# Setup of a fused attention and FFN kernel: constants on VectorE and GpSimd, the first key transfers on ScalarE's queue, the bias sum ahead of the rounding

### What does this kernel compute?

```python
x = x + attn(layernorm(x), Wc_down, Wq_up, Wkv_up, Wc_proj)
x = x + ffn(layernorm(x), ternary_weight, bias, act_scale)

def attn(x, Wc_down, Wq_up, Wkv_up, Wc_proj):
    latent = x @ Wc_down                           # 128 -> 64
    q = (latent @ Wq_up).reshape(16, 512, 16, 8)
    kv = latent @ Wkv_up                           # 64 -> 16
    k, v = kv[..., :8], kv[..., 8:]
    att = einsum('bthd,bsd->bhts', q, k) / sqrt(8)
    att = softmax(where(causal, att, -inf))
    return einsum('bhts,bsd->bthd', att, v).reshape(16, 512, 128) @ Wc_proj

def ffn(x, ternary_weight, bias, act_scale):
    scale = maximum(act_scale, 1e-5)
    x_dq = clip(round(x / scale), -127, 127) * scale
    return einsum('bsi,oi->bso', x_dq, ternary_weight - 1.0) + bias
```

### What was edited?

Three things are moved. GpSimd no longer builds `one_hot`, `above` and the constant rows of `k_rows`; it builds one 32x32 triangle `tri`, and VectorE makes the first two by copies from `ident_b` and `tri`, ahead of its first statistics, while the row memsets and those of `v_ones` come after the statistics (slot 3 of the first turn, which is turn -1). ScalarE issues the six key transfers of batch 0, right after its q1 copy, and SyncE issues only that batch's queries; the constants of ring 0 are moved first, those of rings 1 and 2 after these queries, and TensorE's waits for them are placed at the start of slot 0 of turns 1 to 3. In every turn from turn 3 on, GpSimd computes `x1b` (x1 plus bias) ahead of the rounding of z in slot 7, and no longer after the causal mask of slot 8.

```diff
@@ -272,10 +274,25 @@
         def on(it, stage):
             return stage(it) if isinstance(it, int) else True
 
+        def move_keys(eng, it, ring):
+            wait(eng, kf_done, it + 1)
+            eng.dma_start(k_rows[ring][0:KQ, :], kf[:, :]).then_inc(k_moved, 16)
+            eng.dma_start(k_max[ring][0:KQ, :, 0:PAIR],
+                          kf[:, :].rearrange("p (n t) -> p n t", n=NPAIR)[:, :, 0:PAIR]).then_inc(k_moved, 16)
+            for n in range(0, NPAIR, 2):
+                width = 2 * PAIR * (n + 2)
+                eng.dma_start(k_max[ring][0:KQ, n:n + 2, PAIR:PAIR + width],
+                              kf[:, 0:width].rearrange("p (n t) -> p n t", n=1).broadcast_to([KQ, 2, width])).then_inc(k_moved, 16)
+
         block = ctx.enter_context(nc.Block())
 
         @block.sync
         def _(sp):
+            def move_constants(n):
+                sp.dma_start(q_rows[n][R_MASK:R_MASK + PAIR],
+                             one_hot[:, :].rearrange("p (h t) -> p h t", h=1).broadcast_to([PAIR, H, T])).then_inc(hot_moved, 16)
+                sp.dma_start(k_max[n][R_MASK:R_MASK + PAIR], above[:, :, :]).then_inc(hot_moved, 16)
+
             def move_maxima(b, p, ring):
                 wait(sp, m_split, (2 * b + p + 1) * N_SPLIT)
                 for n in range(PARTS):
@@ -291,16 +308,6 @@
 
             def turn(it, ring):
                 q, m, b, c = (on(it, s) for s in (has_q, has_m, has_b, has_c))
-                if isinstance(it, int) and it == 0:
-                    sp.wait_ge(pool_set, HOT_SET)
-                    for n in range(RING):
-                        sp.dma_start(q_rows[n][R_MASK:R_MASK + PAIR],
-                                     one_hot[:, :].rearrange("p (h t) -> p h t", h=1).broadcast_to([PAIR, H, T])).then_inc(hot_moved, 16)
-                    sp.wait_ge(pool_set, ABOVE_SET)
-                    for n in range(RING):
-                        sp.dma_start(k_max[n][R_MASK:R_MASK + PAIR], above[:, :, :]).then_inc(hot_moved, 16)
-                    sp.wait_ge(pool_set, POOL_SET)
-                    sp.wait_ge(hot_moved, 16 * N_HOT)
                 if b:
                     move_maxima(it - 2, 1, (ring - 2) % RING)
                 if q:
@@ -309,17 +316,17 @@
                     apart(sp, it)
                     wait(sp, max_ready, (it - 2) * NSTEP)
                     apart(sp, it)
-                    wait(sp, kf_done, it + 1)
-                    sp.dma_start(k_rows[ring][0:KQ, :], kf[:, :]).then_inc(k_moved, 16)
-                    sp.dma_start(k_max[ring][0:KQ, :, 0:PAIR],
-                                 kf[:, :].rearrange("p (n t) -> p n t", n=NPAIR)[:, :, 0:PAIR]).then_inc(k_moved, 16)
-                    for n in range(0, NPAIR, 2):
-                        width = 2 * PAIR * (n + 2)
-                        sp.dma_start(k_max[ring][0:KQ, n:n + 2, PAIR:PAIR + width],
-                                     kf[:, 0:width].rearrange("p (n t) -> p n t", n=1).broadcast_to([KQ, 2, width])).then_inc(k_moved, 16)
+                    if isinstance(it, int) and it < RING:
+
+                        sp.wait_ge(rows_set, 3 * (it + 1))
+                    if not isinstance(it, int) or it > 0:
+                        move_keys(sp, it, ring)
                     move_queries(it, ring, q1, 0, q1_done)
                     move_queries(it, ring, q2, 1, q2_done)
                     move_queries(it, ring, q3, 2, q3_done)
+                if isinstance(it, int) and it == 0:
+                    for n in range(1, RING):
+                        move_constants(n)
                 if on(it, has_load):
 
                     wait(sp, ln1_stats, (it + 2) * NT)
@@ -341,6 +348,8 @@
                         sp.dma_start(group_tokens(out[it - 3], a), group(o_sb, a)).then_inc(o_stored, 16)
 
             sp.dma_start(xa[:, 0], tokens(x[0])).then_inc(x_loaded, 16)
+            sp.wait_ge(const_set, N_CONST)
+            move_constants(0)
 
             sp.sem_inc(o_stored, 16 * N_GROUPS)
             run_turns(sp, turn)
@@ -437,6 +446,12 @@
                         steps = scores(it - 2, rb, UNITS - B_FROM + slot)
                     if slot >= B_FROM and m:
                         steps = scores(it - 1, rm, slot - B_FROM)
+                    if slot == 0 and isinstance(it, int) and it == 1:
+                        pe.wait_ge(w_loaded, 16 * N_WEIGHTS)
+                        pe.wait_ge(act_set, 2 + PARTS * PARTS + 2)
+                    if slot == 0 and isinstance(it, int) and 1 <= it <= RING:
+                        pe.wait_ge(hot_moved, 16 * N_HOT * (1 if it == 1 else RING))
+                        pe.wait_ge(rows_set, 3 * it)
                     next(steps, None)
                     next(steps, None)
                     if m:
@@ -498,11 +513,6 @@
                             s = pe.matmul(aux_ps[:, 16 * n:16 * n + 16], k_r[64:KV, 128 * n:128 * n + 128],
                                           ident[64:KV, 64:KV], start=True, stop=True)
                         s.then_inc(aux_filled, 1)
-                    if slot == 0 and isinstance(it, int) and it == 1:
-                        pe.wait_ge(w_loaded, 16 * N_WEIGHTS)
-                        pe.wait_ge(act_set, 2 + PARTS * PARTS + 2)
-                        pe.wait_ge(hot_moved, 16 * N_HOT)
-                        pe.wait_ge(pool_set, POOL_SET)
                     if m:
                         maxima(it - 1, rm, 4 * slot + 3)
 
@@ -583,6 +593,10 @@
                         wait(act, aux_filled, aux_use(it, "Qq") + 1)
                         wait(act, q_moved, it * 16 * PARTS * PARTS)
                         act.copy(places(q1[:, :]), by_place(aux_ps[:, :])).then_inc(q1_done, 1)
+                    if slot == 2 and isinstance(it, int) and it == 0:
+
+                        act.wait_ge(rows_set, 3)
+                        move_keys(act, it, ring)
                     if slot == 9 and isinstance(it, int) and it == 0:
                         act.wait_ge(pe_set, 3)
                         act.copy(wt_T[:, :], pv_ps[:, 0:64].bitcast(BF16)).then_inc(act_set, 1)
@@ -594,13 +608,34 @@
 
         @block.vector
         def _(dve):
-            for n in range(RING):
-                dve.memset(v_ones[n][:, :, :, :], 0.0).then_inc(dve_set, 1)
-            dve.wait_ge(dve_set, RING)
-            for n in range(RING):
-                for e in range(2):
-                    dve.memset(v_ones[n][:, :, e, 16 * e + D:16 * e + 2 * D], 1.0).then_inc(dve_set, 1)
-            dve.wait_ge(dve_set, 3 * RING)
+            dve.memset(above[:, :, :], 0.0).then_inc(const_set, 1)
+            dve.wait_ge(const_set, 1)
+            dve.wait_ge(pool_set, POOL_SET)
+
+            dve.tensor_copy(one_hot[:, :].rearrange("p (a g b) -> p a g b", a=TQ, b=PAIR // TQ),
+                            ident_b[0:PAIR, 0:PAIR].rearrange("p (g b a) -> p a g b", g=1, a=TQ).broadcast_to(
+                                [PAIR, TQ, T // PAIR, PAIR // TQ])).then_inc(const_set, 1)
+            mask = tri[:, :].rearrange("p (n c) -> p n c", n=1)
+            step = PITCH + 2 * PAIR
+            dve.tensor_copy(above[:, :, 0:PAIR], mask.broadcast_to([PAIR, NPAIR, PAIR])).then_inc(const_set, 1)
+            dve.tensor_copy(above[:, :, :].rearrange("p n c -> p (n c)")[:, 2 * PAIR:2 * PAIR + (NPAIR - 1) * step].rearrange(
+                "p (n c) -> p n c", c=step)[:, :, 0:PAIR], mask.broadcast_to([PAIR, NPAIR - 1, PAIR])).then_inc(const_set, 1)
+            dve.tensor_copy(above[:, NPAIR - 1, PITCH - PAIR:PITCH], tri[:, :]).then_inc(const_set, 1)
+
+            def set_up_rows():
+                for n in range(RING):
+
+                    dve.memset(k_rows[n][64:96, :], 0.0).then_inc(rows_set, 1)
+                    dve.memset(k_rows[n][96:128, :], 1.0).then_inc(rows_set, 1)
+                    dve.wait_ge(rows_set, 3 * n + 2)
+                    dve.memset(k_rows[n][96:R_M, :], 0.0).then_inc(rows_set, 1)
+                for n in range(RING):
+                    dve.memset(v_ones[n][:, :, :, :], 0.0).then_inc(dve_set, 1)
+                dve.wait_ge(dve_set, RING)
+                for n in range(RING):
+                    for e in range(2):
+                        dve.memset(v_ones[n][:, :, e, 16 * e + D:16 * e + 2 * D], 1.0).then_inc(dve_set, 1)
+                dve.wait_ge(dve_set, 3 * RING)
 
             def stats(src, st, tiles, signal):
                 for n in tiles:
@@ -681,6 +716,8 @@
                         dve.tensor_tensor(places(q_r[:, :]), by_place(aux_ps[:, :]), places(q1[:, :]),
                                           ALU.subtract).then_inc(aux_free, 1)
 
+                    if isinstance(it, int) and it == FIRST_TURN and at == (3, 1):
+                        set_up_rows()
                     if isinstance(it, int) and it == FIRST_TURN and at == (8, 0):
                         dve.wait_ge(w_loaded, 16 * N_WEIGHTS)
                         dve.tensor_scalar(scale_sb[:, 1:2], scale_sb[:, 0:1], EPS, None, ALU.max).then_inc(dve_set, 1)
```

(39 more changed lines are left out.)

### Where does the old version spend its time?

The page is one execution under the profiler, slowest core; times in us unless marked ns, Lnnn a source line. Parts: engine busy times, 40 slices in busy tenths (PEclk is TensorE's granted clock), DMA queues, the critical chain, the costliest instruction groups (busy, mean ns, idle before and its releaser), DMA issues.

```text
span 697.3 us, 16263 instructions
## 1 busy us (share of the span) xinstructions
PE 602.0 (86%) x4808; PEld 326.0 (47%) x4808; DVE 494.3 (71%) x1245; ACT 444.7 (64%) x894; POOL 468.5 (67%) x657
## 2 busy tenths in 40 slices
PE   1458999898997999998898989899999999998851
PEld 1224455555454555555454545455555555454330
DVE  3157867787786778787687878787979887888122
ACT  2202767776757677776568677777768686767641
POOL 7421766768687576768576776767687876757642
PEclk9995999999999999999999999999999999999985
DMA  7323040404122141404112131404131212200100
GB/s 158 86 60 103 7 124 3 128 18 111 36 67 78 20 115 22 122 20 116 34 50 80 32 114 23 124 17 116 30 101 45 71 55 48 73 17 17 33 16 15
DMA packets 83914, 43.72 MB, mean 63 GB/s; under 512 B 30672, under 2 KB 83728, under 8 KB 83728
## 3 DMA queue, kind: packets, MB, share of 16 engines
q1 hardware_dynamic: 82752, 42.34, 23.3%
q10 hardware_dynamic: 1072, 0.27, 0.2%
HBM read 8.66 MB, written 4.19 MB: 18 GB/s over the span
## 4 chain that ended last, share of the span: by engine, by line
PE 41%; POOL 16%; ACT 15%; issue 11%; SPq 9%; DVE 4%; DMA 3%; ACTq 0%; POOLq 0%; DVEq 0%
PE pv_ps L402 13%; PE max_ps L427 10%; ACT probs L538 9%; POOL probs L815 7%; PE score_ps L380 6%; SPq L290 4%; DMA q_rows<-m_parts 3%; POOL ln L784 2%; ACT z L564 2%; SPq L318 2%; PE score_ps L383 2%; PE aux_ps L473 2%; PE aux_ps L462 2%; PE aux_ps L411 1%; PE score_ps L387 1%
## 5 line engine op out<-in xcount | busy, mean ns | idle before, releaser
L625 DVE TENSOR_REDUCE neg_max<-max_ps 128x1 f32<-128x352 f32 (+15 forms) x768 | 376.2, 525 | 139.8 <-PE max_ps L427 138.5
L538 ACT ACTIVATE probs<-score_ps 128x512 f32<-128x512 f32 x640 | 344.3, 605 | 88.6 <-PE score_ps L380 68.6
L815 POOL TENSOR_SCALAR_AFFINE_SELECT probs<-probs 128x512 f32<-128x512 f32 x256 | 280.1, 1107 | 152.3 <-ACT probs L538 152.0
L427 PE MATMUL max_ps<-k_max,q_rows 104*128 104x32 bf16 (+15 forms) x1024 | 244.9, 306 | 18.6 <-DVE neg_max L625 10.2
L427 PEld LDWEIGHTS max_ps<-k_max,q_rows 104*128 104x128 bf16 x1024 | 122.7, 149 | 139.8 <-DVE neg_max L625 81.8
L402 PE MATMUL pv_ps<-probs,v_ones 128*32 128x512 f32 (+3 forms) x2048 | 182.3, 452 | 6.4 <-POOL probs L815 2.9
L380 PE MATMUL score_ps<-q_rows,k_rows 107*128 107x512 bf16 x256 | 90.5, 396 | 22.3 <-ACT probs L538 17.7
L402 PEld LDWEIGHTS pv_ps<-probs,v_ones 128*32 128x32 f32 x2048 | 47.9, 110 | 73.7 <-issue 57.6
L383 PE MATMUL score_ps<-q_rows,k_rows 107*128 107x384 bf16 x256 | 77.8, 331 | 0.3 <-ACT probs L538 0.3
L564 ACT ACTIVATE z<-x,ln 128x128 f32<-128x128 f32 x64 | 26.4, 483 | 61.4 <-POOL ln L823 61.4
L384 PE MATMUL score_ps<-q_rows,k_rows 107*128 107x128 bf16 x256 | 56.1, 219 | 0.0
(11 more groups left out here) (86 smaller groups left out, 541.3 us busy)
## 6 DMA issues: line engine op xcount, KB each, us to landing
q_rows<-q SPq DMA_DIRECT2D x144, 128.0 KB
xa<-in_L_attn_x_dram SPq DMA_DIRECT2D x16, 256.0 KB, 4.6
xr<-in_L_attn_x_dram SPq DMA_DIRECT2D x64, 64.0 KB, 2.5
out_dram<-o_sb SPq DMA_DIRECT2D x64, 64.0 KB, 2.1
k_max<-kf SPq DMA_DIRECT2D x16, 144.0 KB
k_max<-kf SPq DMA_DIRECT2D x16, 108.0 KB
q_rows<-one_hot SPq DMA_DIRECT2D x3, 512.0 KB, 6.7
q_rows<-m_parts SPq DMA_DIRECT2D x96, 8.0 KB, 2.5
```

The costliest lines, as they stand in the source:

```text
L427: s = pe.matmul(max_ps[:, k % 3, n * width:n * width + width], half[:, i:8 * T:NTILE], k_max[ring][0:K_MAX, n64, PAIR * second:PAIR * seco ...
L538: act.activation(probs[kind][:, 512 * n:512 * n + 512], score_ps[:, (ring + chunk) % 3], ACT.Exp, scale=SCALE).then_inc(exp_done, 1)
L625: dve.tensor_reduce(neg_max[:, p, tiles[0]:tiles[0] + n], src, AX_X, ALU.max, negate=True).then_inc(max_done, 1)
L815: pool.affine_select(out=v, in_=v, compare_op=ALU.is_ge, fill=0.0, base=0, pattern=[[0, 4], [1, TQ], [TQ, 8]], channel_multiplier=-1).then ...
```

### What were the times without the change?

| | before |
|---|---|
| time, median of 3 runs | 699.42 us (697.46 to 699.68) |
| profiled execution, own time | 699.03 us |
| profiled execution, span | 697.3 us |
| PE busy | 602.0 us (86%) |
| VectorE (DVE) busy | 494.3 us (71%) |
| ScalarE (ACT) busy | 444.7 us (64%) |
| GpSimd (POOL) busy | 468.5 us (67%) |
| chain that ended last: PE | 41% |
| chain: POOL, ACT, issue, SyncE's queue (SPq) | 16%, 15%, 11%, 9% |

### Did it help?

Change in run time: +0.83%.

The changed kernel took 702.45 us (median of 6 runs, 701.69 to 703.81); the kernel before, timed again beside it, took 696.79 us (6 runs, 694.72 to 699.68). The ratio is 1.0083, 95% interval 1.0056 to 1.0109: 4 to 8 us slower. The profiled execution after took 703.57 us, with a span of 701.9 us; that of before had a span of 697.3 us and, with 699.03 us, was one of the slower ones of its kernel.

A forecast was written before the change was run, and what follows sets the result against it. TensorE was taken to bound the steady turns (86% busy), a serial chain of waits the setup; gains of 5 (constants) + 4.5 (queues) + 1 (end) = 10.5 us took 699.4 to 689 us, range 684 to 695.

The forecast's parts named there:

- The step that failed: Steady turns: the sum delays rounding and one causal mask by up to 1.8 us, but GpSimd mostly has slack; counted nothing.
- The opposite way out: Steady batches: bias sum pushes a mask onto TensorE's path in each of 13, 16 us, about 705 us; slower: chance 0.06.
- The constants: Setup: most mask building leaves GpSimd for VectorE, ready at 3 to 6.5 us; xn 4 to 6 us earlier, about 5.
- The feared microsecond at k_r: Setup: row memsets moved to VectorE may delay k_r by up to a microsecond.
- The two transfer queues: Setup: ScalarE issues keys beside SyncE's queries, about 5.5 us for the longer stream, starting 0.6 us later; saves about 4.5 us.
- The end: Last turn: the bias sum leaves VectorE's lower clip (1.48 us against 0.42 us) for the wait for z; saves 1 us.
- That all of the setup's gain lasts: After setup: all its gain should last, since turn 1 repeats the serial chain and TensorE-bound turns only start earlier.
- The constants of the other two rings: Turns 2 and 3: later constants for two rings are needed only there, so they are hidden.

### Why was the prediction wrong?

The prediction was 689 us, faster with a chance of 0.90; the kernel became 5.7 us slower (696.79 to 702.45 us).

**The main cause is the bias sum ahead of the rounding of z.** Moved alone in the kernel before, it took the time from 697.15 to 707.96 us; put back alone in the changed kernel, it took the time from 702.45 to 694.72 us. The sum takes 1.27 us on GpSimd and makes the rounding that much later. VectorE meets its wait for the rounding between two pairs of maxima reductions and cannot pass it: it stood 0.92 us there in the turn looked at, and 0.77 us or more in each of the 16 turns. The clip behind the wait then ran beside GpSimd's causal masks and took 1.29 us, where it had taken 0.42 us with GpSimd idle. TensorE's maxima products waited for VectorE 23.2 us in the whole run, against 10.2 us before (20.5 us where only the sum was moved), and most turns grew by 0.9 to 1.0 us. Two further kernels show that it is the wait at this place: with the sum kept in the same slot but behind the rounding the kernel took 695.82 us, and with the sum ahead of it but VectorE's clip one place later, 695.46 us. The slow clip alone costs less: with the sum right behind the rounding it took 1.26 us without a wait, and turns were 38.1 us against 37.8 us with the sum put back and 38.8 us in the changed kernel.

**The step that failed** is the one that counted nothing for the steady turns, because GpSimd mostly has slack there. GpSimd did have it: it had stood idle for 1.04 us in front of the causal mask behind the rounding, so that mask came only 0.15 us later, and the two kernels just named kept it as late and still got back 6.6 and 7.0 us of the 7.7 us. The slack that mattered was that of the engine which waits for the rounding. Before the change VectorE waited for it in only 2 of 16 turns, and in the other 14 the rounding ended 0.25 to 0.42 us before the clip began (330.67 and 330.93 us in the turn looked at), less than the 1.27 us by which the sum would delay it. That could be read before the change. The opposite way out that the prediction named, a bias sum of 1.26 us or more that pushes a mask onto TensorE's path in 13 batches, came out near the measured time (705 and 702.45 us) partly by luck: it goes through the mask, which is the wrong path, it puts the cost at 16 us where 7.7 to 10.8 us were measured, and it stands beside a setup gain that was too large. The chance of 0.06 for a slower kernel was too small.

**How the miss adds up.** 10.5 us faster were forecast and 5.7 us slower measured, 16.2 us apart. By the medians, the moved sum makes 8.7 us of this (1 us of gain forecast, 7.7 us of loss measured), and the rest of the change 7.1 us (9.5 us of gain forecast, 2.4 us measured with the sum put back); what is left is the difference between two timings of the kernel before (696.79 and 697.15 us). The two do not simply add: with the sum moved in both kernels, the new setup was worth 5.5 us (707.96 and 702.45 us; 4.1 us by their ratios to their own kernels before). Why it is worth more there is open.

**The constants: right in the time, with a missed limit.** 5 us were expected from moving them off GpSimd, and the first xn came 5.7 us earlier. The large memset took 1.87 us on VectorE, within the 4.5 us allowed, and the statistics ended only 0.2 us later than before. GpSimd had the layer norm arithmetic ready at 7.67 us, earlier than the 8.5 to 11.5 us forecast for xn; but ScalarE, which the prediction did not look at, issued its transfers of `part_col` until 9.53 us and began xn at 9.58 us. The cheaper constants and this unseen limit partly cancel, so the closeness of the number is in part luck. That the transfers hold xn back is read from this order and was not tried. The feared microsecond at k_r did not appear.

**The two transfer queues: mis-sized.** 4.5 us were expected from keys and queries side by side, taking each queue to keep its 0.6 to 0.9 us a transfer; at most 1 us came. With ScalarE issuing, the nine query transfers took 9.98 us instead of 5.88 us, and the fifteen transfers together 10.6 us instead of 11.1 us (24.58 to 35.67 us). With the keys put back on SyncE in the new setup the first maxima started 0.6 to 0.8 us later, and the time was 694.46 us, against 694.72 us with two queues. So what limits is shared by both. The Trainium skill says so in "DMA: Bandwidth & Descriptors", "Issuing engines are not separate DMA queues": transfers from all issuing engines run on the same 16 DMA engines, and issuing from several saves only sequencer time. These runs agree; here even of the issue time only half a microsecond was saved. Whether it is the making of the transfers or their carrying that fills up was not tried.

**The end: right.** 1 us was expected from taking the sum off the last clip; from the last rounding to the end of the span it was 9.4 us instead of 10.3 us.

**That all of the setup's gain lasts: wrong in part.** In the changed kernel the first maxima came 6.6 us and the first scores 6.1 us earlier (60.08 and 66.14 us), but the setup without the moved sum was only 2.4 us faster in the medians (interval of the ratio 0.9947 to 0.9995). The constants of the other two rings were counted as hidden, since they are needed only in turns 2 and 3. But SyncE issues them, from 29.56 to 35.36 us in the changed kernel, ahead of its load of x for batch 2, and VectorE waited 2.0 to 2.7 us for this load in the five profiles with the new setup and not at all in the two with the old one; from the first maxima to the first scores these five lost at most 0.6 us. Another place is seen. At the head of turn 3 TensorE waited 1.3 us for the rows of maxima in both profiles with the old setup, and 1.6 to 2.2 us in the five with the new one. In two of these five (2.2 and 1.9 us; the keys back on SyncE, and the sum right behind the rounding) the granted clock then fell to 0.77 and 0.66 in the five microseconds around it, that is to the 1.2 GHz level for a part of them, and ScalarE's first two copies of the products with v lay 20.9 and 20.6 us apart, against 18.4 us with the old setup and 18.7 to 18.8 us in the other three. Why this wait is longer, and how often the clock falls in untraced runs, is open; so is the rest of the difference. The 2.4 us themselves are loose: their interval is 0.3 to 3.7 us.

### What carries over to other kernels?

Before work is moved ahead of an instruction that another engine waits for, read how long before the waiter that instruction ends, not how much idle time its own engine has: 0.26 us of lead against 1.27 us of added work gives 1.0 us, and most turns grew by 0.9 to 1.0 us here. A wait inside an in-order stream holds back all that stands behind it, so place it where the lead is larger, or put independent work in front of it. Count transfers on two queues as one stream until a trace shows two at full rate. When an engine is relieved, look at what the next one in the chain still has to do first: here ScalarE's own transfers took 1.9 us of what the earlier arithmetic offered.

### What did the runs show of the hardware?

- The clip on VectorE (128x512 f32 from SBUF to SBUF) took 0.42 us with GpSimd idle, and 1.26 to 1.29 us when it started beside GpSimd's bias sum or masks. The Trainium skill, "GPSIMD Engine Reference", "Key points", says that GpSimd shares its SBUF interfaces with VectorE and contends with VectorE instructions in a 2-port mode or with two SBUF inputs; the traces show such a slowing, though not the mode in which VectorE ran. The three operations of the clip together took 36.4 us before and 37.2 us after, so the slowing moved from one to another more than it grew (the upper clip of the turn shown took 0.91 us before and 0.41 us after); what counts is which of them stands in front of the maxima.
- The bias sum itself took 1.82 us (median of 16) before, where in the turn shown it ran beside the last operation of the clip on VectorE (both start at 333.99 us), and 1.27 us in its new place.
- The memset of 32x4352 bf16 took 3.71 us on GpSimd; on VectorE it ran as 32x2176 32-bit elements in 1.87 us.
- VectorE's int32 to bf16 conversion of 128x128 took 2.77 us while GpSimd did its large memset, and 0.21 us in the new setup.
- At the head of turn 3, waits of TensorE of 1.3 to 1.7 us left the granted clock at 1.00, and in the two profiles with waits of 1.9 and 2.2 us it was 0.66 and 0.77 over the five microseconds around them. In the first of these two, sixteen products of 128x384 then took 1.94 us at a granted clock of 0.50, against 1.07 us in a steady turn of the changed kernel.
